# Attention of a vision tower: the projection of a pair of heads, in one piece or in two in the order of TensorE

## What was changed

The projection of a pair is cut in two functions. Queries and keys stay in the odd step t; the values of the same pair go to the end of the even step t + 1, behind its logits, turn and weighing. ScalarE's copy of the values moves along, to the even step, behind its exponential and its output copies. VectorE's order stays. The first image, projected in the first steps, is projected as before.

```diff
--- before.py
+++ after.py
@@ -751,7 +751,7 @@
                                                 yT(g)[:, f, i * NT + c * TC:i * NT + (c + 1) * TC], w["ident"][0:m, 0:m])
                 t.then_inc(hT_psum, 1)
 
-            def project(j, p):
+            def project_qk(j, p):
 
                 u, g, i = 6 * j + p, j // GROUP, j % GROUP
                 after(pe, qk_ok, u)
@@ -761,6 +761,10 @@
                     mm(out, w["qkv_lo"][:, cols], xT_lo(g)[:, i, :], start=True, stop=False)
                     t = mm(out, w["qkv_hi"][:, cols], xT_hi(g)[:, i, :], start=False, stop=True)
                 t.then_inc(qk_psum, 1)
+
+            def project_v(j, p):
+
+                u, g, i = 6 * j + p, j // GROUP, j % GROUP
                 after(pe, v_ok, u)
                 for c in range(2):
                     cols = slice((2 * H1 + 2 * p) * DH1, (2 * H1 + 2 * p + 2) * DH1)
@@ -823,19 +827,24 @@
                 x_bias(0, j)
             pe.wait_ge(kb_ok, JOBS)
             for p in range(2):
-                project(0, p)
+                project_qk(0, p)
+                project_v(0, p)
             for t in STEPS:
                 if t < TOTAL:
                     make_logits(t)
                 if t < 4:
-                    project(0, t + 2)
+                    project_qk(0, t + 2)
+                    project_v(0, t + 2)
                 if 0 <= t - 2 < TOTAL:
                     turn(t - 2)
                 if 0 <= t - 3 < TOTAL:
                     weigh(t - 3)
                 j, p = (t - 5) // H1 + 1, (t - 5) % H1 // 2
                 if t >= 5 and t % 2 == 1 and j < nimg:
-                    project(j, p)
+                    project_qk(j, p)
+                j, p = (t - 6) // H1 + 1, (t - 6) % H1 // 2
+                if t >= 6 and t % 2 == 0 and j < nimg:
+                    project_v(j, p)
                 if t >= H1 + 6 and (t - 6) % H1 == 0:
                     output((t - 6) // H1 - 1)
                 g = group_at(t)
@@ -919,8 +928,8 @@
                     exponent(t)
                 if t >= 4 and t % 2 == 0 and (t - 4) // 2 < TOTAL // 2:
                     take_out((t - 4) // 2)
-                j, p = (t - 5) // H1 + 1, (t - 5) % H1 // 2
-                if t >= 5 and t % 2 == 1 and j < nimg:
+                j, p = (t - 6) // H1 + 1, (t - 6) % H1 // 2
+                if t >= 6 and t % 2 == 0 and j < nimg:
                     take_v(j, p)
                 g = group_at(t)
                 n = at(t, g, IN_AT, 1, GROUP)
```

## What the kernel has to compute

```python
qkv = (x @ qkv_w.T).reshape(b, n, 3, HEADS, HEAD_DIM).transpose(2, 0, 3, 1, 4)
q, k, v = (qkv[0], qkv[1], qkv[2])
attn = jnp.einsum('bhqd,bhkd->bhqk', q, k) * scale
r_p_k = tab_kv[iv] + tab_kh[ih]
attn = attn + jnp.einsum('bhqd,qkd->bhqk', q, r_p_k) * scale
attn = jax.nn.softmax(attn, axis=-1)
out = jnp.einsum('bhqk,bhkd->bhqd', attn, v)
r_p_v = tab_vv[iv] + tab_vh[ih]
out = out + jnp.einsum('bhqk,qkd->bhqd', attn, r_p_v)
out = out.transpose(0, 2, 1, 3).reshape(b, n, QKV_DIM)
return out @ proj_w.T + proj_b
```

## The kernel as it stood

| | |
|---|---|
| time, median of 3 runs | 4538.1 us (4538.04 to 4539.8) |
| the profiled execution's own time | 4533.96 us |
| its span in the profile | 4532.2 us |
| TensorE (PE) busy | 4314.4 us, 95% |
| VectorE (DVE) busy | 2386.6 us, 53% |
| ScalarE (ACT) busy | 1911.6 us, 42% |
| GpSimd (POOL) busy | 1135.5 us, 25% |
| mean granted clock of TensorE | 0.979 of full speed |

### One profiled run, no edit

One profiled execution on the slowest core, in us unless ns is written; L12 is line 12 of the kernel. 1 busy time (PEld: TensorE's weight loads), 2 busy tenths in 40 slices (PEclk: granted clock), 3 DMA queues, 4 the chain that ended last, 5 costly groups with the idle time before them and its releaser, 6 DMA issues. The chain is left out here.

```text
span 4532.2 us, 86588 instructions
## 1 busy us (share of the span) xinstructions
PE 4314.4 (95%) x30892; PEld 4205.0 (93%) x30892; DVE 2386.6 (53%) x6808; ACT 1911.6 (42%) x6051; POOL 1135.5 (25%) x1557
## 2 busy tenths in 40 slices
PE   6969999999999999999999999999589999999999
PEld 6959999999999999999999989988489999999999
DVE  3126556656656655665665665556444444444444
ACT  0014544444454455445444445434134444444443
POOL 0002222222222232223223222223122222222222
PEclk9979999999999999999999999999789999999999
DMA  7733121112112112012112111111211111111110
GB/s 220 210 89 75 27 53 30 34 37 48 32 33 54 24 43 52 18 41 49 25 44 47 28 36 44 29 35 22 57 29 29 29 29 29 28 28 28 28 29 22
DMA packets 243859, 208.74 MB, mean 46 GB/s; under 512 B 53700, under 2 KB 229625, under 8 KB 243072
## 3 DMA queue, kind: packets, MB, share of 16 engines
q1 hardware_dynamic: 224658, 187.02, 17.1%
q10 hardware_dynamic: 17740, 11.93, 0.9%
q0 software_dynamic: 1056, 4.45, 0.4%
HBM read 134.94 MB, written 68.36 MB: 45 GB/s over the span
## 5 line engine op out<-in xcount | busy, mean ns | idle before, releaser
L974 POOL TENSOR_TENSOR arena<-arena 98x392 f32<-98x392 f32 x768 | 644.2, 839 | 2113.3 <-DVE arena L1032 2113.2
L895 ACT ACTIVATE arena<-banks,arena 98x196 f32<-98x196 f32 x1536 | 636.5, 419 | 869.4 <-DVE arena L1027 861.2
L778 PE MATMUL banks<-sb_kx,arena 96*98 96x196 f32 x3072 | 646.9, 333 | 39.4 <-issue 39.4
L808 PE MATMUL banks<-arena,sb_vx 98*96 98x196 f32 x3072 | 642.3, 332 | 0.8 <-DVE arena L1037 0.8
L1027 DVE TENSOR_REDUCE arena<-banks 98x2 f32<-98x392 f32 x768 | 430.7, 561 | 256.1 <-PE banks L778 244.9
L778 PEld LDWEIGHTS banks<-sb_kx,arena 96*98 96x98 f32 x3072 | 467.8, 166 | 45.8 <-issue 41.0
L808 PEld LDWEIGHTS banks<-arena,sb_vx 98*96 98x96 f32 x3072 | 445.3, 165 | 6.4 <-issue 0.9
L1037 DVE COPY arena<-banks 98x392 f32<-98x392 f32 x768 | 426.3, 555 | 7.6 <-PE banks L787 6.6
L1020 DVE COPY arena<-banks 64x196 f32<-64x196 f32 x384 | 135.8, 354 | 528.1 <-PE banks L762 528.1
L787 PE MATMUL banks<-sb_ident,arena 98*98 98x98 f32 x3072 | 391.1, 250 | 13.1 <-POOL arena L974 6.0
L888 ACT COPY sb_vx<-banks 98x256 f32<-98x256 f32 x384 | 142.9, 372 | 603.2 <-PE banks L769 603.2
(11 more groups left out here) (240 smaller groups left out, 8143.3 us busy)
## 6 DMA issues: line engine op xcount, KB each, us to landing
arena<-in_xI SPq DMA_DIRECT2D x72, 384.0 KB, 4.8
bias_rows<-arena SPq DMA_DIRECT2D x32, 588.0 KB, 3.7
arena<-bias_rows SPq DMA_DIRECT2D x256, 73.5 KB, 2.7
sum_rows<-arena SPq DMA_DIRECT2D x256, 73.5 KB, 2.5
arena<-sum_rows SPq DMA_DIRECT2D x128, 147.0 KB, 2.5
arena<-h_attended SPq DMA_DIRECT2D x128, 147.0 KB
arena<-h_by_class SPq DMA_DIRECT2D x224, 72.0 KB
h_attended<-arena SPq DMA_DIRECT2D x64, 147.0 KB
```

The lines of the kernel that those rows point to most:

```text
L778: t = mm(psum[0:TC, L0 + k % 2, c * NT:(c + 1) * NT], qx[0:KQ, h, c * TC:(c + 1) * TC], kx[0:KQ, h, :], start=True, stop=True)
L808: t = mm(psum[0:KQ, bank_of(pair_use(u)), (k % 2) * NT:(k % 2 + 1) * NT], vx[0:TC, kc, k % H1, :], pT[0:TC, k % 2, kc, :], start=(kc == 0) ...
L895: e = nc.scalar.activation(prob[0:TC, k % 3, c, :], psum[0:TC, L0 + k % 2, c * NT:(c + 1) * NT], ACT.Exp, bias=nmax[0:TC, k % 3, c:c + 1], ...
L974: tt(pr, pr, prec[0:TC, k % 3].rearrange("p (c o) -> p c o", o=1).broadcast_to([TC, 2, NT]), ALU.mult).then_inc(prob_ok, 1)
```

## Measured

Run time stayed within half a per cent, up by 0.28%.

The changed kernel took 4551.11 us (median of 12 runs, 4542.24 to 4557.0), beside 4537.97 us for the kernel before on the same chip (median of 12): a ratio of 1.0028, with a 95% interval of 1.0019 to 1.0037. It is slower, by 0.28% or 12.7 us of 4538 (the medians are 13.1 us apart). The instructions are the same in number as before, 86588, and the busy times hardly differ: TensorE's went from 4314.4 to 4318.3 us, and the largest difference, ScalarE's, is from 1911.6 to 1894.4 us.

A forecast was written before the change was run, and what follows sets the result against it. The prediction took TensorE itself to set the attention stage's time, with its matmuls unchanged, so only waits could answer and little would come back. The sum was 4538 - 2 = 4536 us, range 4527 to 4545.

The forecast's parts named there:

- Only waits can answer, TensorE runs end to end: Attention on TensorE: matmuls stay the same and run without gaps; 0.88 us per pair merely moves, so only waits can change.
- The waits of the turns are all that can be given back, and little of it will be: TensorE's waits for turned probabilities to be copied or scaled, 10.9 us: all a smoother order could give back, little expected.
- The eight long waits are a transfer issued late, which 0.88 us hardly shifts: TensorE ahead of logits, once a group, 38.5 us: taken for a late transfer, each moving perhaps a microsecond either way.
- The strongest other side: ScalarE's values copy behind output copies delays odd heads' exponentials: 0.03 us in each of 384 pairs, 4550 us; chance slower 0.13.
- The sum, 2 us to the better: Whole kernel: 4538 - 2 = 4536 us, called no change within 0.2%; chance of the same 0.67.

## Review

### Why the prediction was wrong

The prediction gave 4536 us (4527 to 4545), no change, and the kernel took 4551 us. The main cause: in each group of eight images TensorE waits at two places for a chain that starts at the end of the queries and keys of an odd step and whose length it can't change. The values of steps 41 and 47 (of the group's 96) used to run within these chains, ahead of the waits. The change moved them behind, so the waits grew by about the 0.88 us of the values: the transposes of outputs from 1.15 to 2.03 us in seven groups (8.0 to 14.2 us in all), and the eight long waits for the bias rows, ahead of logits, from 38.5 to 43.5 us in all. That is 11.2 us of the measured 12.7; in the profile TensorE's idle time in the attention grew by 13.3 us in all, and its busy time by 0.3 us. With the change at these two places alone the kernel took 1.0027 times the time of before (1.0016 to 1.0038); with the change everywhere but there 1.0002 times (0.9993 to 1.0011).

- "Only waits can answer, TensorE runs end to end": right for this change. TensorE was busy 2630.7 us of the attention before and 2631.0 us after, the queries and keys still take 1.34 us and the values 0.88 us, and dividing 46 of 48 pairs of a group cost nothing that could be measured.
- "The waits of the turns are all that can be given back, and little of it will be" (turns are the transposes of probabilities): right. They were 10.9 us and are 5.6 + 4.8 = 10.4 us. The values lie inside their slack before and after.
- "The eight long waits are a transfer issued late, which 0.88 us hardly shifts": this step failed. The prediction allowed these waits a microsecond each either way and put nothing into its sum. The transfer is issued late, but by a chain that is fixed to the queries and keys of step 45 (VectorE, GpSimd's sort, three entries of one DMA queue, 12.18 us before and 12.08 us after). When a wait ends at a fixed distance from an event, the question is not whether the transfer shifts but how much work TensorE has in that stretch. It lost the values of step 47, and the wait shown grew from 4.59 to 5.37 us.
- The waits of the transposes of outputs were put at nothing without a reason, and this failed too: the sum leaves them out. They were 8.0 us in seven waits, beside the 10.9 us of the turns that it did count, and became 14.2 us. Here the values of step 41 were all that stood between the queries and keys and the transposes that wait for VectorE.
- The strongest other side was given as 4550 us, near the measured 4551 by luck, for its reason is one that the runs rule out: ScalarE's copy of the values behind the output copies, with a little lost in each pair. With 46 of 48 pairs divided that copy is at its new place, and the time is that of before.
- The sum, 2 us to the better, thus missed two terms of 6.2 and 5.0 us. The second is not 0.88 us in every group: in the first six groups the long waits went from 4.4 to 4.8 us each to 5.2 to 5.6 us, and in the last two, where they were 5.7 and 5.6 us before, they did not grow; why these two were longer before isn't shown. Three more waits ahead of logits, 2.5 us in all, come and go between profiles.

The waits alone don't give the time of every variant, because TensorE's clock takes part. With the values of step 47 alone put back the long waits fell to 4.6 us as they should, yet the kernel took 1.0047 times the time of before, no less than with the whole change. In its trace the clock fell towards 1.2 GHz behind all seven transposes' waits of 2.03 us, where it did so behind two of seven with the whole change. Over the attention TensorE was idle 7.1 us less than with the whole change, but was busy 15.0 us longer (2646.0 beside 2631.0 us).

What stays open: why the same wait of 2.03 us brings a fall in one kernel and mostly not in the other. Also the two profiled executions differ by 19.0 us of span, more than the medians do. Of this, 13.6 us lie in the attention up to the eighth long wait, and the rest behind it, mostly at the start of the feed-forward part, whose code is the same: in 60 us counted from the end of a wait of 15.8 to 15.9 us that both have there the granted clock was 0.87 before and 0.73 after. It was 0.73 too in the other two kernels that divide the values of step 41, and 0.86 and 0.87 in the two that put them back. That is one execution of each, and beside the 13.6 us the medians (13.1 us apart) leave little room for it, so it is not claimed for the change.

### What to carry to other kernels

A saturated engine still has a few waits a period; list all of them, and for each ask which event its end is tied to and which work the engine does between that event and the wait. Work that is moved from ahead of such a wait to behind it can cost its full length, although the work itself is unchanged; a division that is free at 46 places can lose everything at two. A wait that the profile calls "issue" should be followed into the DMA queue before it is called independent of the change.

### What the runs showed of the hardware

A wait of TensorE of 2.03 us was at times followed by its lower clock: in seven groups of seven in one kernel (granted clock 0.50 to 0.65 over the next 4 us), in two of seven in another (0.57 and 0.68), in one of seven in a third (0.59); never behind a wait of 1.15 us in seven groups each of three kernels (1.00 each). Behind each of the eight waits of 4.4 to 5.7 us ahead of logits it was 0.50 to 0.57 over the next 4 us before the change, and behind those of 5.2 to 5.6 us after it 0.50. The clock was the full one up to the wait in the case looked at (1.00 from 1550 to 1563 us, where TensorE was busy 12.92 of 13 us). Behind a wait of 2.03 us with a fall the engine did 17 to 22 matmuls in 4 us, and 31 in the groups of the changed kernel where the clock stayed at 1.00. The Trainium skill's page "TensorE: Matmul & The Clock Gate", in its Part 1 on the clock gate, says that the clock gate's events in a trace show the half and the full rate alone, none between. The traces agree: the granted clock on record in the six profiles is 0.50 or 1.00 throughout, and the figures between are means of windows that hold some of both.
